# First block's feed-forward as plain products from sign codes; projection weights stored from the ring

## The edit

- Block 0's f1, f2 and f3 become plain products: the raw booleans are turned into fp8 codes of +1 or -1 (function `codes`), and TensorE reads these codes where they were made, 1024 matmuls of 512 columns for each product. Ring pieces are not used in these three stages.
- All 96 units of weight sums are made there, in a new sequence of operations, with 4 raw, 4 code and 3 result buffers; five of the seven sums come from the result buffer, the other two from the codes. No units are made beside qkv 0 and qkv 1.
- Each piece of qkv 0 and wo 0 is stored to DRAM as bf16 from the ring by SyncE's queue, and its slot is loaded again after that. All later projections load bf16. The DRAM-to-DRAM transfers are gone.
- The evacuations of the plain products are one ScalarE or VectorE operation each.

```diff
 XN = 56 * KIB
-STG = 88 * KIB
+G0 = 80 * KIB
+Y0 = (40 * KIB, 48 * KIB, 88 * KIB, 96 * KIB)
+RAW = (32 * KIB, 36 * KIB, 71 * KIB, 75 * KIB)
+CODE = tuple((40 + 4 * n) * KIB for n in range(4))
...
-        out.setdefault((m // 4, m % 4), []).append(j)
+        out.setdefault((m // per, m % per), []).append(j)
     return out
 
...
+    def code_store(e, u):
+        e.wait_ge(sCode, u + 1)
+        e.dma_start(out=w8_unit(u, 5, 7),
+                    in_=code(u)[:, 0:512].bitcast(U8).rearrange(
+                        "p (k f) -> p k f", k=2)).then_inc(sCSt[u % 4], 16)
+
+    def made_store(e, u):
+        e.wait_ge(sMade, u + 1)
+        e.dma_start(out=w8_unit(u, 0, 5),
+                    in_=made(u).bitcast(U8).rearrange("p (k f) -> p k f", k=5)
+                    ).then_inc(sMSt[u % 3], 16)
+
+    def all_stored(e):
+        for n in range(4):
+            e.wait_ge(sCSt[n], 16 * (N_UNITS // 4))
+        for n in range(3):
+            e.wait_ge(sMSt[n], 16 * (N_UNITS // 3))
+
+    def written_back(e, count):
+        for n in range(NS):
+            last = max(x for x in range(count) if x % NS == n)
+            e.wait_ge(sWB[n], 16 * back_count(last))
 
     def x_load(e, use):
...
-                def ring_load(stage, early):
+                def ring_load(stage):
                     kind, i = stage
...
-                            src = (wo_h if early else wob_h)[p]
+                            src = (wob_h if i else wo_h)[p]
                         if n >= NS:
                             gw.wait_ge(sPc, n - NS + 1)
+                            if n - NS < BACK:
+                                gp.wait_ge(sWB[n % NS], 16 * back_count(n - NS))
                         gp.dma_start(out=piece(n), in_=src[:, q * 1024:(q + 1) * 1024]
                                      ).then_inc(sW[1][n % NS], 16)
...
-                ring_load(("wo", 1), True)
-                ring_load(("qkv", 2), True)
-                for c in range(COPIES_0, 66):
-                    gw.wait_ge(sPc, BASE["f1", 1] + 7 * (c - COPIES_0) + 1)
-                    copy(c)
-                gp.wait_ge(sCpO, 16 * 32)
-                ring_load(("wo", 2), False)
-                gp.wait_ge(sCpQ, 16 * 34)
-                ring_load(("qkv", 3), False)
-                ring_load(("wo", 3), False)
+                ring_load(("qkv", 0))
+                ring_load(("wo", 0))
+                written_back(gp, BASE["wo", 0])
+                ring_load(("qkv", 1))
+                gp.wait_ge(sTr, 4 * (zrow(0, 1, 3) + 1))
+                for u in range(N_UNITS):
+                    if u == 2:
+                        gw.wait_ge(sPc, BASE["f1", 0])
+                    if u >= 4:
+                        gp.wait_ge(sMade, u - 3)
+                    gp.dma_start(out=raw(u).bitcast(U8), in_=k_h[u // 32][u % 32]
+                                 ).then_inc(sRaw[u % 4], 16)
+                written_back(gp, BACK)
+                ring_load(("wo", 1))
+                ring_load(("qkv", 2))
+                ring_load(("wo", 2))
+                ring_load(("qkv", 3))
+                ring_load(("wo", 3))
                 for use in X_POOL:
                     x_load(gp, use)
...
+                def write_back(stage, p):
+                    dst = wqb_h[QKV_ORDER[p]] if stage[0] == "qkv" else wob_h[p]
+                    for q in range(4):
+                        n = BASE[stage] + 4 * p + q
+                        sy.wait_ge(sW[1][n % NS], 16 * LAND[n][1])
+                        sy.dma_start(out=dst[:, q * 1024:(q + 1) * 1024],
+                                     in_=piece(n)).then_inc(sWB[n % NS], 16)
 
                 for tl in range(4):
...
@@ -627,24 +659,30 @@
                             in_=x_h[tl * 128:tl * 128 + 128,
                                     hf * 2048:(hf + 1) * 2048]
                             ).then_inc(sRow[tl], 16)
-                gen_load(sy, 0)
-                gen_load(sy, 1)
-                for u in range(U_QKV0):
-                    gen_store(sy, u)
...
-                for what, m in EARLY_TOKENS:
-                    if what == "x":
-                        x_store(sy, (1, 0, m))
-                        if m != 3:
-                            x_load(sy, (1, 0, {0: 2, 2: 1, 1: 3}[m]))
-                    else:
-                        gen_store(sy, m)
-                        if m + 2 < U_EARLY:
-                            gen_load(sy, m + 2)
-                for stage in ORDER[3:]:
+                for p in range(34):
+                    write_back(("qkv", 0), p)
+                    if p == 5:
+                        x_load(sy, (0, 1, 0))
+                for p in range(32):
+                    write_back(("wo", 0), p)
+                    if p in (8, 14, 20):
+                        x_load(sy, (0, 1, (p - 2) // 6))
+                x_load(sy, (1, 0, LN_ORDER[1][0]))
+                for n, tl in enumerate(LN_ORDER[1]):
+                    x_store(sy, (1, 0, tl))
+                    if n < 3:
+                        x_load(sy, (1, 0, LN_ORDER[1][n + 1]))
+                code_store(sy, 0)
+                code_store(sy, 1)
+                for u in range(N_UNITS):
+                    made_store(sy, u)
+                    if u + 2 < N_UNITS:
+                        code_store(sy, u + 2)
+                    if u == N_UNITS - 12:
+                        x_load(sy, (2, 0, 0))
+                x_store(sy, (2, 0, 0))
+                all_stored(sy)
+                for stage in ORDER[6:]:
                     if stage[0] in FFN:
                         ring_load(stage)
...
+                def plain_ready(layer, c):
+
+                    if c < 16:
+                        tw.wait_ge(sE0, 16 * layer + c + 1)
+                    else:
+                        tw.wait_ge(sE1, 16 * layer + c - 15)
+
+                def plain_hidden(layer, src, due, ai):
+
+                    for p in range(16):
+                        for o in range(2):
+                            tile = 32 * layer + 2 * p + o
+                            b = ROT[tile % 3]
+                            bank(b)
+                            for x in range(32):
+                                kk, r, ch = x // 16, x // 8 % 2, x % 8
+                                u = 32 * layer + 2 * p + kk
+                                c = 16 * r + 8 * kk + ch
+                                at = PLACE[r][o] * 1024 + ch * 128
+                                if x % 16 == 0:
+                                    tw.wait_ge(sCode, u + 1)
+                                if layer == 1 and p == 0 and o == 0:
+                                    plain_ready(0, c)
+                                out, mv = pb[b][:, :], src(c)
+                                if layer == 0:
+                                    out = out.rearrange("p (t n) -> p t n", t=4)
+                                m = t.matmul(out, code8(u)[:, at:at + 128], mv,
+                                             start=(x == 0), stop=(x == 31))
+                                if o == 1 and x % 16 == 15:
...
+                                    for j in due.get((tile, e), []):
+                                        att(ai, j)
+                            free[b] = ((sE0, sE1)[o], 16 * layer + p + 1)
+
...
+                def plain_last():
+
+                    for j in range(4):
+                        for kq in range(8):
+                            u = 64 + 8 * j + kq
+                            tw.wait_ge(sCode, u + 1)
+                            for b in range(8):
+                                o, tl = b // 4, b % 4
+                                if kq == 0:
+                                    bank(b)
+                                for x in range(4):
+                                    r, ch = x // 2, x % 2
+                                    c = 16 * r + 2 * kq + ch
+                                    at = PLACE[r][o] * 1024 + ch * 512
+                                    if j == 0 and b == 0:
+                                        plain_ready(1, c)
+                                    m = t.matmul(
+                                        pb[b][:, :],
+                                        chunk0(0, c)[:, tl * 128:tl * 128 + 128],
+                                        code8(u)[:, at:at + 512],
+                                        start=(kq == 0 and x == 0),
+                                        stop=(kq == 7 and x == 3))
+                                if b == 7:
+                                    m.then_inc(sUsed, 1)
...
                             for j in range(120, 128 + ATT_TAIL):
                                 att(0, j)
+                    elif stage == ("f1", 0):
+                        tw.wait_ge(sTev, 4 * (zrow(1, 0, 3) + 1))
+                        plain_hidden(0, x0_moving, att_due(1), 1)
+                    elif stage == ("f2", 0):
+                        plain_hidden(1, lambda c: chunk0(G0, c), att_due(1), 1)
...
 
```

(160 more changed lines are left out.)

165 lines of the change are left out of this document (81 added, 84 removed).

## What the kernel has to compute

```python
x = x + layernorm(attention(layernorm(x)) @ Wo)      # Wqkv: 4096 x (4096 + 2*128), 32 heads,
                                                     # one shared key and value head, alibi, causal
h = relu(s0 * layernorm(x) @ sign(k0)) * 2           # k0, k1, k2: 4096 x 4096 booleans, sign is +1 or -1
h = relu(s1 * ei(h) @ sign(k1)) * 2                  # ei: the last 20% of the features times -4
x = x + layernorm(s2 * ei(h) @ sign(k2))
```

## Where the time went without the edit

| | before |
|---|---|
| timed runs | 5936.83 and 6511.51 us |
| profiled execution, its own time | 5967.87 us |
| its span on the slowest core | 5966.3 us |
| spans of the eight cores | 5883.1 to 5966.3 us |
| TensorE, VectorE, ScalarE, GpSimd busy | 85%, 38%, 23%, 12% |
| HBM read, written | 1093.01 MB, 224.40 MB |

### One profiled run, no edit

How to read it: one execution, slowest core, us unless ns; L and a number is a source line. 1 busy time by engine, 2 the same in 40 slices (tenths; PEclk the granted TensorE clock), 3 DMA queues, 4 the chain that set the end, 5 groups by cost and what they waited for, 6 DMA issues and landing times.

```text
span 5966.3 us, 95551 instructions; the slowest of 8 cores (5883.1 to 5966.3 us)
## 1 busy us (share of the span) xinstructions
PE 5063.6 (85%) x33922; PEld 3133.8 (53%) x33922; DVE 2280.6 (38%) x5615; ACT 1344.2 (23%) x3353; POOL 732.7 (12%) x1302
## 2 busy tenths in 40 slices
PE   5667897766766778898999989999899999999994
PEld 3333343455554423344688844444688854478841
DVE  3443214355555553222344423222344421654323
ACT  2211111232211100111654400111965510100000
POOL 1111222101101011222000001222000022000000
PEclk9888999978888889899999999999999999999986
DMA  7667999856566788999777798776233345776544
GB/s 156 138 137 151 167 168 216 197 156 175 167 171 165 184 209 197 184 185 195 155 167 170 161 188 228 233 210 200 83 96 96 98 133 166 243 219 200 144 125 145
DMA packets 406127, 1011.22 MB, mean 169 GB/s; under 512 B 45411, under 2 KB 74212, under 8 KB 383076
## 3 DMA queue, kind: packets, MB, share of 16 engines
q0 software_dynamic: 161632, 488.72, 40.4%
q1 hardware_dynamic: 244036, 516.39, 29.0%
HBM read 1093.01 MB, written 224.40 MB: 221 GB/s over the span
## 4 chain that ended last, share of the span: by engine, by line
PE 61%; DMA 23%; DVE 7%; issue 3%; ACT 3%; DVEq 2%; SPq 0%; POOL 0%; ACTq 0%; POOLq 0%
PE pb L846 20%; PE pb L802 12%; PE pb L882 11%; PE pb L772 10%; DMA w<-xf 7%; DMA w<-big 6%; PE pb L686 4%; PE pb L721 3%; DMA ring<-wo 3%; ACT tmp L1337 2%; DMA ring<-wq 2%; DMA ring<-w 1%; DMA ring<-wob 1%; DVE xf L948 1%; DMA big<-x 1%
## 5 line engine op out<-in xcount | busy, mean ns | idle before, releaser
L846 PE MATMUL pb<-big,ring 128*128 128x256 bf16 x14336 | 1837.8, 280 | 31.2 <-DVE big L1108 9.3
L846 PEld LDWEIGHTS pb<-big,ring 128*128 128x128 fp8e4 x14336 | 1438.7, 101 | 323.2 <-issue 48.7
L1337 ACT ACTIVATE tmp<-pb,eb_sb 128x64 bf16<-128x64 f32 (+4 forms) x2720 | 1003.0, 504 | 1486.6 <-DVE pb L1063 905.7
L772 PE MATMUL pb<-big,ring 128*128 128x512 bf16 x4224 | 983.5, 391 | 47.8 <-DMA ring<-wq 39.9
L802 PE MATMUL pb<-ring,big 128*128 128x512 bf16 x4096 | 935.3, 391 | 76.3 <-DMA ring<-wo 60.1
L882 PE MATMUL pb<-ring,big 128*128 128x512 fp8e4 x3584 | 841.8, 401 | 74.7 <-DMA ring<-w 28.1
L686 PE MATMUL pb<-Vb,tmp 128*128 128x129 bf16 x4352 | 482.9, 225 | 476.4 <-ACT tmp L1337 277.3
L802 PEld LDWEIGHTS pb<-ring,big 128*128 128x128 bf16 x4096 | 405.3, 100 | 600.1 <-issue 155.7
L772 PEld LDWEIGHTS pb<-big,ring 128*128 128x128 bf16 x4224 | 419.1, 100 | 559.1 <-issue 118.7
L882 PEld LDWEIGHTS pb<-ring,big 128*128 128x128 bf16 x3584 | 364.3, 102 | 549.6 <-issue 248.1
L686 PEld LDWEIGHTS pb<-Vb,tmp 128*128 128x128 bf16 x4352 | 347.6, 100 | 579.1 <-issue 531.9
(11 more groups left out here) (104 smaller groups left out, 2864.1 us busy)
## 6 DMA issues: line engine op xcount, KB each, us to landing
ring<-w SPq DMA_DIRECT2D x1344, 256.0 KB, 3.3
ring<-wq POOLq DMA_DIRECT2D x408, 256.0 KB, 11.5
ring<-wo POOLq DMA_DIRECT2D x256, 256.0 KB, 9.2
ring<-wob POOLq DMA_DIRECT2D x256, 256.0 KB, 5.1
w<-xf POOLq DMA_DIRECT2D x64, 896.0 KB, 7.1
xf<-x SPq DMA_DIRECT2D x50, 1024.0 KB, 10.5
wqb<-wq POOLq DMA_DIRECT2D x34, 1024.0 KB, 9.8
ring<-wqb POOLq DMA_DIRECT2D x136, 256.0 KB, 4.9
```

The source lines that it names most:

```text
L772: m = t.matmul(out, piece(n)[:, (c % 8) * 128:(c % 8 + 1) * 128], xn_moving(c), start=(c == 0), stop=(c == 31))
L846: m = t.matmul(half2(bk), piece8(n)[:, c * 128:(c + 1) * 128], op_moving(src, SLOT_OF[k], c), start=(c == 0 and k in (0, 1, 2, 6)), stop=( ...
L1337: m = s.activation(PT[:, g % 4, off:off + w], pb[S0 + g % 2][:, off:off + w], AF.Exp, bias=eb[:, col:col + 1], scale=SCALE)
```

## Forecast, written ahead of the run

It took DMA to bound the first output projection and counted TensorE's work elsewhere; from 5936.83 us, 90 - 60 + 45 + 155 + 70 = 300 saved gave 5650, said as 5680 us for contention, range 5480 to 5880.

## Measured

Run time went down by 10.3%.

| | before | after |
|---|---|---|
| undisturbed timed runs | 5930.92 to 5936.83 us | 5316.37 to 5328.61 us |
| ratio, with its 95% interval | | 0.8968, 0.8955 to 0.8982 |
| profiled execution, its span | 5966.3 us | 5318.4 us |
| TensorE, VectorE, ScalarE, GpSimd busy | 85%, 38%, 23%, 12% | 93%, 39%, 26%, 12% |
| HBM read | 1093.01 MB | 761.66 MB |

The median over all runs is 5328.61 us after and 6119.17 us before; both hold executions in which one or both dies had a lower clock, which the ratio leaves out. The kernel became 10.3% faster.

What follows compares the result with a forecast made beforehand.

Steps and rivals of the forecast that it cites:

- the hidden products take 740 us: Block 0's feed-forward: its two hidden layers were put at 740 us of 1000 us for the whole, 1155 us before.
- the attention beside them at some 230: Block 0's feed-forward: the second block's attention adds some 230 us to plain products near 665 us at full clock.
- TensorE 330 us of work: First projection: TensorE has some 330 us of work at full clock.
- VectorE's 4.7 us for a unit: Block 0's feed-forward: VectorE makes 96 units at an estimated 4.7 us each, 450 us.
- The last product of block 0: Block 0's feed-forward, last layer: 260 us, its 6.9 us a unit called tight for raw loads.
- The first projection was put at 390 us: First projection: estimated at 390 us against about 480 us before, 90 us saved.
- ScalarE's wait for the masks: First projection: the 358.4 us that ScalarE's exponentials wait for VectorE's masks would go.
- The first output projection, bound by DMA at 2.6 us a piece: First output projection: load with cast 1.75 us, 2.6 with the store; 350 us instead of 290, 60 lost.
- The second projection was to save 45 us: Second projection: reading bf16 with no units beside it, it goes from 320 to 275 us.
- the next two stages were to save 70: Second block's output projection and the next projection: both read bf16, 70 us saved.
- nothing can be won in the later blocks: After the second block's attention output: nothing to win, as TensorE is busy 387 of 400 us at clock 1.00.
- The way in which it was to end slower: Ring of 10 slots: 45 us cycles make 264 pieces take 1190 us instead of 770, end 6060 us; slower 0.06.

## Looking back

### Why the prediction had the direction right and the size too small

The forecast was 5680 us, 4.3% under the 5936.83 us it started from; the change brought 10.3%, and the 5316.37 to 5328.61 us measured lie below its range of 5480 to 5880 us. (The savings that it added up, 300 us, lead from 5936.83 to 5637 us, not to the 5650 it wrote; this changes nothing else.)

The main cause of the measured gain is that making the weight sums for the feed-forward no longer stops VectorE. Before, VectorE waited 327 us in the hidden products of block 0 (f1 and f2) for stores of units out of its one result buffer, some 6.3 us each, and the attention's masks stood behind that wait in its order; ScalarE's exponentials need the masks, and TensorE was idle 285.7 us in front of the attention's second product, which needs the exponentials. With the 64 units of block 0's feed-forward made but not stored, this stage of the kernel before fell from 905 to 565 us. With no units at all it took 495 us and the first projection 290 instead of 490. With a DRAM-to-DRAM transfer, a heavier load, in place of each store and no wait it took 730 us, so the wait by itself was worth at least 175 us. The changed kernel takes 555 us there, and TensorE is busy in 553.5 of them; no instruction of VectorE waits for a store in this stage any more.

Where the 350 us of this stage came from, by TensorE's own account: its idle time fell from some 305 us to 2. Its busy time fell by another 110 us for the same columns (598 us before, 488.5 in the kernel before without units), since the clock granted before was 0.82 on the mean of the stage, between full speed (2.4 GHz) and half (1.2 GHz), with idle gaps throughout, and 1.00 (2.4 GHz) once the gaps were gone. The plain products then take back 65 us of busy time (553.5 against 488.5), as they stream a seventh more columns. The Trainium skill, TensorE: Matmul & The Clock Gate, "What's actually happening", says that activity lifts the array from half rate to full rate and that idleness lowers it again. The trace agrees, with 0.82 where TensorE was idle a third of the time and 1.00 where it was not.

Point by point:

- That the hidden products take 740 us was the step that failed, and it carries most of the miss: 555 measured. The bound was named rightly, TensorE, but its work was added up wrongly. It put the products at two thirds of 665 us, 443, which holds (the last product, of half as many matmuls, took 221.2 us), and the attention beside them at some 230. The groups of the attention's matmuls do add up to 217 us in this stage before and to 189 after, but their records overlap with those of other matmuls: all groups after add up to 685 us, while TensorE is busy 553.5. If the products take their 442 us, the attention adds only 111. For the other 68 of the 740 us the forecast gave no term; no such stall came. The same step failed in the first projection: it gave TensorE 330 us of work, where the two kernels without units and without stores of pieces beside it took 290 and 285 us.
- VectorE's 4.7 us for a unit nearly held: its eight operations took 322 us for some 65 units in this stage, 5.0 us each.
- The last product of block 0 was put at 260 us for fear of raw loads coming late; it took 220 us, and TensorE was busy in all of them. Its 1024 matmuls of 512 columns took 221.2 us, 216 ns each (the 379 ns in the row below is the mean length of one record, and the records overlap). The Trainium skill, TensorE: Matmul & The Clock Gate, "Back-to-back issue gap", has two figures for 512 columns: 216 ns by its formula for a single gap, and some 131 ns in a stream of weight loads and matmuls. The trace is such a stream and agrees with the first; the second is not met here.

```profile
L951 PE MATMUL pb<-big 128*128 128x512 fp8e4 x1024 | 221.2, 379 | 1.0 <-DVE big L1096 1.0
```

- The first projection was put at 390 us and took 370. The forecast did not say how 390 follows from 330 us of TensorE's work and 136 pieces at 2.6 us of DMA time, 354 us. The second term held: the stage had a DMA share of 1.00 and took 2.7 us a piece. The first was too large, as without the stores of pieces the stage took 285 us. So the number came out near partly by luck. The forecast also misread a row: the 171.6 us of VectorE's waits cover 0 to 1100 us, and only 36.0 of them lie in the first projection; another row, of masks behind the same stores, had 159.2 us there. And ScalarE's wait for the masks, 358.4 us in this stage, did not go but fell to 229.8 us. It no longer mattered: TensorE waited 159 us for what comes of the masks in this stage before, and under 5 us after.
- The first output projection, bound by DMA at 2.6 us a piece: 350 us were forecast and 345 measured, at a DMA share of 1.05. This term held. With the stores taken out it took 260 us, and a load with its cast landed in 8.7 us instead of 13.6. The Trainium skill, DMA: Bandwidth & Descriptors, "Queues, rings and completion order", says that each DMA engine takes its queues in turn, packet by packet. That agrees with these two landing times, though no run here shows the turns themselves.
- The second projection was to save 45 us and saved 75; the next two stages were to save 70 and saved 60. With every projection reading fp32 the changed kernel came to a ratio of 0.8982 (0.8959 to 0.9006), against 0.8968 (0.8955 to 0.8982) as it is. So storing the projection weights from the ring and reading them as bf16, one part of the change, gave nothing that can be measured: 170 us paid in the first two stages, 175 got back in the five projections after them.
- That nothing can be won in the later blocks was wrong by some 40 us; they came out 83 us shorter in the two traces. The last product of block 1 fell from 230 us (TensorE busy 204.14, DMA share 0.95) to 195 us (0.56), with the DRAM-to-DRAM transfers gone; in the kernel before with all 66 of those transfers moved beside block 1 the same product took 310 us. Another 40 us lie in the last product of all, for which TensorE was busy 234 us on the core shown before, at a granted clock of 0.81, but 194 us on cores 0 and 7; they are this core's (and core 4's) and not the change's.
- The way in which it was to end slower, stores and loads of pieces blocking one another at 45 us for each turn of the ring's ten slots, did not come. GpSimd waited 158.5 us for stores in the first output projection, and the 264 pieces took 715 us against 760 before.

Was it the buffers or the rest of the rearrangement? With the result buffers of the changed kernel laid on one place, it took 5418.44 us, 97 more, and the hidden products 605 us, not 905. The wait came back at 2.6 us a unit, where it was 6.3 in the kernel before. So the two extra buffers alone explain a seventh of this stage's gain. What the rest is owed to is argued and was not tried: a shorter wait (640 KB from SyncE's queue, landing in 3.8 us there, against 896 KB from GpSimd's in 6.5 us) and VectorE's lighter load, 393 us of work and 153 of waits in 600 us there, against 495 of work and 327 of waits in 910. The form of the product is not a cause: the seven half-sized products without any units took 495 us, 60 less than the plain ones. The traffic of the stores, as against the wait, holds at most 165 of the 340 us: with a heavier DRAM-to-DRAM transfer for each store and no wait the stage took 730 us.

### What to carry to other kernels

A wait of an in-order engine for its own side work costs whatever is queued behind it: look in the waits for instructions that are "released" by a transfer they have nothing to do with, and add their times up. The sum tells where to look, not what it costs: taking out the stores behind 327 us of such waits gained 340 us here, low clock included, but 153 us of them in the changed kernel cost only 50. When summing an engine's work from groups whose records overlap, calibrate the sum against a stretch where the engine is full, else the bound is too high. Block 1's hidden products in the kernel before are such a stretch: TensorE is busy 553 of 560 us at clock 1.00, and its groups add up to some 740. A transfer that is added in a DMA-bound stage to make later loads smaller has to be weighed stage by stage: here it was a draw.

### What the runs showed of the hardware

- DRAM-to-DRAM transfers weigh on the others more than stores from SBUF of the same size: in the kernel before with a 896 KB copy in place of each 896 KB store, ring pieces landed in 16.3 us instead of 4.4, and raw loads in 14.7 instead of 7.5. Part of this is pace, as the same transfers passed in 730 us and not in 910; but GpSimd's queue also took more DMA time for them, 62.0% of 730 us against 37.9% of 910.
- In the kernel before with its late units made but not stored, VectorE's 492 us of work in 565 us, with masks and evacuations among it, left TensorE idle for only 53 us: density alone did little, waits of some 6 us at a time did.
